# One packed register load a page, a subtraction on VectorE, maxima ahead of scores, and routing in uneven chunks

**Profile.** How to read it: one execution, slowest core, us unless ns; L and a number is a source line. 1 busy time by engine, 2 the same in 40 slices (tenths; PEclk the granted TensorE clock), 3 DMA queues, 4 the chain that set the end, 5 groups by cost and what they waited for, 6 DMA issues and landing times. The chain is left out here.

```text
span 1722.2 us, 46263 instructions
## 1 busy us (share of the span) xinstructions
PE 1339.9 (78%) x16924; PEld 976.7 (57%) x16924; DVE 1312.4 (76%) x2731; ACT 1227.6 (71%) x2099; POOL 946.3 (55%) x1166
## 2 busy tenths in 40 slices
PE   1799999847776766764899999999868528888886
PEld 0577777624444444443666666666668426666664
DVE  7799999847888888886789999999827815555553
ACT  1799999878787788761888888888757415555553
POOL 1465655427777787783333334343314757776775
PEclk9999999989999999996999999999956669999999
DMA  9400000090000000000000000000001222222210
GB/s 315 126 4 4 3 4 4 3 286 1 1 1 1 1 1 1 1 1 19 2 3 3 3 3 18 24 22 21 3 1 51 95 82 81 77 79 78 80 54 20
DMA packets 64218, 67.88 MB, mean 39 GB/s; under 512 B 14091, under 2 KB 59663, under 8 KB 64016
## 3 DMA queue, kind: packets, MB, share of 16 engines
q1 hardware_dynamic: 54208, 47.96, 9.4%
q0 software_dynamic: 7440, 17.06, 2.8%
q10 hardware_dynamic: 2368, 0.02, 0.1%
HBM read 35.14 MB, written 32.88 MB: 39 GB/s over the span
## 5 line engine op out<-in xcount | busy, mean ns | idle before, releaser
L775 ACT ACTIVATE a_exp<-a_score_t 128x1024 f32<-128x1024 f32 x256 | 263.3, 1028 | 38.8 <-PE a_score_t L566 37.9
L1160 POOL TENSOR_TENSOR b_hidden<-b_hidden,b_shifted 128x508 f32<-128x508 f32 x128 | 161.8, 1264 | 118.0 <-DVE b_hidden L1010 117.8
L840 POOL TENSOR_TENSOR a_split<-ctx,a_split 128x256 f16<-128x256 f32 x64 | 43.0, 672 | 271.0 <-ACT a_split L794 271.0
L1167 POOL TENSOR_TENSOR b_hidden<-b_hidden,b_scales 128x512 f32<-128x512 f32 x128 | 168.3, 1319 | 2.3 <-ACT b_scales L1142 2.3
L941 PE MATMUL b_hid<-b_x_turned,w1t 128*128 128x512 f16 x512 | 138.3, 395 | 26.6 <-DVE b_hidden L1010 23.3
L697 DVE TENSOR_REDUCE a_neg_max<-a_score 128x8 f16<-128x1024 f32 x128 | 155.9, 1218 | 2.5 <-PE a_score L551 1.9
L694 DVE TENSOR_REDUCE a_maxes<-a_score 128x8 f32<-128x1024 f32 x128 | 155.4, 1214 | 0.2
L1345 PE MATMUL e_bank<-e_wt,e_turned 128*128 x1092 | 151.1, 280 | 0.1
L806 ACT ACTIVATE a_k_turned<-a_turn 128x1024 f16<-128x1024 f16 x128 | 130.7, 1021 | 5.6 <-PE a_turn L601 5.6
L1010 DVE SCALAR_TENSOR_TENSOR b_hidden<-b_hid,taps,b_hidden 128x508 f32<-128x508 f32 x128 | 94.7, 740 | 51.8 <-ACT b_shifted L1122 51.8
L963 PE MATMUL b_peaks<-ident,b_hidden 128*128 128x128 f32 x512 | 84.0, 288 | 57.5 <-ACT b_hidden L1102 49.0
(11 more groups left out here) (244 smaller groups left out, 3978.2 us busy)
## 6 DMA issues: line engine op xcount, KB each, us to landing
e_rows<-blank SPq DMA_DIRECT2D x1, 12012.0 KB, 38.7
e_page<-e_rows SPq DMA_DIRECT2D x91, 132.0 KB, 2.1
x<-in_x SPq DMA_DIRECT2D x3, 2048.0 KB, 18.5
ctx<-in_ctx SPq DMA_DIRECT2D x1, 4096.0 KB, 26.9
a_q_turned<-a_neg_max_t SPq DMA_DIRECT2D x256, 2.0 KB
ctx<-in_ctx SPq DMA_DIRECT2D x1, 3072.0 KB, 16.4
a_exp<-in_L_ffn_w SPq DMA_DIRECT2D x2, 1024.0 KB, 9.0
x<-in_x SPq DMA_DIRECT2D x1, 1536.0 KB, 16.1
```

The lines of the kernel that those rows point to most:

```text
L775: nc.scalar.activation(exp32[:, u % 2, 2 * p:2 * p + 2, :], score_t[:, :].rearrange("p (g n) -> p g n", g=2), ACT.Exp, scale=DH ** -0.5 / ...
L1160: nc.gpsimd.tensor_tensor(dst, dst, shifted[:, c % 2, :].rearrange("p (t k) -> p t k", k=P)[:, :, 0:P - 1], ALU.add).then_inc(conv_ok, 1)
L1167: nc.gpsimd.tensor_tensor(h, h, scales[:, (u - back) % 2, :], ALU.mult).then_inc(mult_ok, 1)
```

**Timings so far.**

| what | value |
|---|---|
| median of 3 runs | 1724.06 us (1722.15 to 1724.6) |
| the profiled execution: its time, its span | 1723.98 us, 1722.2 us |
| mean granted TensorE clock | 0.939 of full speed |
| PE (matmul) busy | 1339.9 us, 78% |
| DVE (VectorE) busy | 1312.4 us, 76% |
| ACT (ScalarE) busy | 1227.6 us, 71% |
| POOL (GpSimd) busy | 946.3 us, 55% |
| second attention ends, routing begins | about 1257 us |
| last scatter of the routing issued | about 1399 us |
| page loop | about 1400 us to the end |

**Task.**

```python
x = x + tanh(g_xattn[1]) * xattn1(layernorm(x), ctx)      # 16 heads, relu projections, softmax
h = layernorm(x)
scores = sigmoid(h @ gate_weight.T)                        # 8 experts in 4 groups
choice = scores + bias
# the two best groups are kept, then the two best experts in them
topk_idx  = top_k(where(in_best_groups, choice, 0), 2)
topk_w    = scores[topk_idx] / (scores[topk_idx].sum(-1) + 1e-20)
for e in range(8):
    y += combine_w[e] * ((silu(h @ gate_proj[e].T) * (h @ up_proj[e].T)) @ down_proj[e].T)
x = x + tanh(g_ffn[1]) * y
```

**Modification.** The two expert offsets of a page are packed into one 32-bit word, read with one register load and taken apart by mask and shift; the load moves from the head of a step to just ahead of the activation transposes of the step before. The weights are separate tensors for each part and half. The low half of a page's tokens is computed on VectorE, no longer on GpSimd. In the second attention TensorE turns the maxima ahead of the first scores, and VectorE takes the layer-norm statistics one step later and after the copy of the maxima. The routing takes five chunks of 8, 16, 16, 16 and 8 tiles; in a chunk's array of classes the blank tile moves from the last place to the first, and the counts with it.

```diff
-CHUNKS = TILES // CT
+SIZES = (8, 16, 16, 16, 8)
+CHUNKS = len(SIZES)
+PACK = 11
...
-    FL, STATS = VL + 1, VL + (2 if layer else 3)
+    FL, STATS = VL + 1, VL + 3
...
-                    if run_scores:
-                        do_scores(i - SL, uS, 0)
                     if run_exps and layer:
                         if inside(i - 2, TILES):
                             reach(pe, ql_ok, i - 1)
                         turn_maxima(i - EL, uE)
+                    if run_scores:
+                        do_scores(i - SL, uS, 0)
...
                         nc.vector.tensor_copy(neg_max_t[:, uE % 2, :], neg_turned).then_inc(m_copied, 1)
+                    if layer and inside(i - STATS, TILES):
+                        take_stats(i - STATS)
...
-                    if layer and inside(i - STATS, TILES):
-                        take_stats(i - STATS)
...
-        wt = sb("wt", [P, 2, DC, EXPERTS * 2 * P], F16)
-        down_t = sb("down_t", [P, 2, EXPERTS * D], F16)
+        wt = [[sb(f"wt{part}{c}", [P, EXPERTS * 2 * P], F16) for c in range(DC)] for part in range(2)]
+        down_t = [sb(f"down_t{part}", [P, EXPERTS * D], F16) for part in range(2)]
...
-                    wide = (CT + 1) * CLASSES
-                    nc.tensor.matmul(place_ps[:, 0:wide], tri[:, :], hot[:, :, :].rearrange("p t c -> p (t c)"), start=True, stop=False,
-                                     skip_group_check=True)
-                    for t in range(CT):
-                        n = CT - t
-                        last = nc.tensor.matmul(place_ps[:, (t + 1) * CLASSES:wide].rearrange("p (t c) -> p t c", c=CLASSES), ones[:, :],
-                                                hot[:, t:t + 1, :].broadcast_to([P, n, CLASSES]), start=False, stop=(t == CT - 1),
                                                 skip_group_check=True)
+                    n = SIZES[j]
+                    nc.tensor.matmul(place_ps[:, 0:(n + 1) * CLASSES], tri[:, :], hot[:, 0:n + 1, :].rearrange("p t c -> p (t c)"),
+                                     start=True, stop=False, skip_group_check=True)
+                    for t in range(n):
+                        last = nc.tensor.matmul(place_ps[:, 0:(t + 1) * CLASSES].rearrange("p (t c) -> p t c", c=CLASSES), ones[:, :],
+                                                hot[:, t + 1:t + 2, :].broadcast_to([P, t + 1, CLASSES]), start=False, stop=(t == n - 1),
+                                                skip_group_check=True)
...
+                        j, k = part_of[q + 2]
+                        if j and k == min(4, SIZES[j] // 2 - 1):
+                            places(j - 1)
...
+                def load_experts_of(g):
+                    pe.wait_ge(page_in[g % PR], 16 * (g // PR + 1))
+                    both = pe.value_load(page[0:1, g % PR, FIRST:FIRST + 1].bitcast(I32))
+                    chosen[g] = [both & ((EXPERTS - 1) * D), (both >> PACK) & ((EXPERTS - 1) * D)]
+
...
-                                                        wt[:, wpart, d, bass.ds(chosen[k], D)], start=(n == 0 and d == 0 and k == 0),
+                                                        wt[wpart][d][:, bass.ds(chosen[k], D)], start=(n == 0 and d == 0 and k == 0),
...
-                                                    down_t[:, wpart, bass.ds(chosen[k], D)], start=(n == 0 and k == 0),
+                                                    down_t[wpart][:, bass.ds(chosen[k], D)], start=(n == 0 and k == 0),
...
                 chosen = {}
+                load_experts_of(0)
                 for s in range(PAGES + 3):
                     if inside(s, PAGES):
-                        pe.wait_ge(page_in[s % PR], 16 * (s // PR + 1))
-                        chosen[s] = [pe.value_load(page[0:1, s % PR, FIRST + k:FIRST + k + 1].bitcast(I32), min_val=0, max_val=(EXPERTS - 1) * D)
-                                     for k in range(TOP)]
                         turn_tokens(s)
                     if inside(s - 1, PAGES):
                         first_products(s - 1, chosen[s - 1])
                     if inside(s - 3, PAGES):
                         second_products(s - 3, chosen[s - 3])
+                    if inside(s + 1, PAGES):
+                        load_experts_of(s + 1)
                     if inside(s - 2, PAGES):
                         turn_acts(s - 2)
...
-                    then(nc.vector.tensor_scalar(here[:, :, FIRST - D:FIRST - D + TOP].bitcast(I32), pair[:], float(D), None, ALU.mult))
+                    then(nc.vector.scalar_tensor_tensor(out=both[:, :, 0], in0=both[:, :, 1], scalar=float(2 ** PACK), in1=both[:, :, 0],
+                                                        op0=ALU.mult, op1=ALU.add))
+                    then(nc.vector.tensor_scalar(here[:, :, FIRST - D].bitcast(I32), both[:, :, 0], float(D), None, ALU.mult))
...
-                    if j + 1 < CHUNKS:
+                    if j < 3:
                         make_low(j)
...
+                def low(g):
+                    dve.wait_ge(high_ok, g + 1)
+                    nc.vector.tensor_tensor(parts[:, g % 2, 1, :], centred[:, g % 2, :], parts[:, g % 2, 0, :], ALU.subtract).then_inc(low_ok, 1)
+
                 centre(0)
+                low(0)
                 for s in range(PAGES + 4):
                     if inside(s, PAGES):
                         copy_tokens(s)
...
                     if inside(s - 4, PAGES):
                         add_input(s - 4)
+                    if inside(s + 1, PAGES):
+                        low(s + 1)
                     if inside(s - 1, PAGES):
                         activate(s - 1)
...
-                def low(g):
-                    pool.wait_ge(high_ok, g + 1)
-                    nc.gpsimd.tensor_tensor(parts[:, g % 2, 1, :], centred[:, g % 2, :], parts[:, g % 2, 0, :], ALU.subtract).then_inc(low_ok, 1)
...
-                low(0)
                 for s in range(PAGES + 4):
                     if inside(s - 2, PAGES):
                         low_acts(s - 2)
-                    if inside(s + 1, PAGES):
-                        low(s + 1)
```

More of the change, by code:

```diff
@@ L1214, in turned_to @@
             if n < 2:
-                return wt[:, part, c, :].rearrange("p (e w k) -> p e w k", e=EXPERTS, w=2)[:, :, n, :]
-            return down_t[:, part, :].rearrange("p (e c k) -> p e c k", e=EXPERTS, c=DC)[:, :, c, :]
+                return wt[part][c][:, :].rearrange("p (e w k) -> p e w k", e=EXPERTS, w=2)[:, :, n, :]
+            return down_t[part][:, :].rearrange("p (e c k) -> p e c k", e=EXPERTS, c=DC)[:, :, c, :]
         normed = sb("normed", [P, NR, 2 * D])
@@ L1255, in expert_stage @@
         in_ps, both_ps, a_ps, out_ps = banks[0:2], banks[2:4], banks[4:6], banks[6:8]
-        pairs = CT // 2
+        first_tile = [sum(SIZES[:j]) for j in range(CHUNKS + 1)]
         last_pair = TILES // 2
+        part_of = [(j, k) for j in range(CHUNKS) for k in range(SIZES[j] // 2)]
+        assert max(SIZES) <= CT and first_tile[CHUNKS] == TILES
         with nc.Block() as block:
@@ L1282, in logits_pair @@
                 def logits_pair(q):
-                    j, k = q // pairs, q % pairs
+                    j, k = part_of[q]
                     pe.wait_ge(t_copied, q + 1)
@@ L1320, in _ @@
                     logits_pair(q)
-                    if q >= pairs and q % pairs in (1, 4):
-                        turn_expert(q // pairs - 1, (1, 4).index(q % pairs))
+                    j, k = part_of[q]
+                    if 1 <= j <= 3 and k in (1, 4):
+                        turn_expert(j - 1, (1, 4).index(k))
                     if q + 2 < last_pair:
                         turn_pair(q + 2)
-                    if q + 2 >= pairs and (q + 2) % pairs == 4:
-                        places((q + 2) // pairs - 1)
+                        j, k = part_of[q + 2]
+                        if j and k == min(4, SIZES[j] // 2 - 1):
+                            places(j - 1)
                 places(CHUNKS - 1)
@@ L1396, in make_low, with compare @@
                     nc.vector.scalar_tensor_tensor(out=lo[n], in0=raw[n], scalar=WS, in1=hi[n], op0=ALU.mult, op1=ALU.subtract).then_inc(lo_made, 1)
-                def compare(values, ahead, n):
+                def compare(values, ahead, n, count):
                     h, at = n // 2, 0
                     while h:
-                        v = values[:, :, :].rearrange("p t n -> p (t n)").rearrange("p (b s k) -> p b s k", s=2, k=h)
-                        a = ahead[:, :, at:at + h].rearrange("p (b s i) k -> p b s i k", s=2, i=h)
-                        shape = [P, CT * n // (2 * h), h, h]
+                        v = values[:, 0:count, :].rearrange("p t n -> p (t n)").rearrange("p (b s k) -> p b s k", s=2, k=h)
+                        a = ahead[:, 0:count * n, at:at + h].rearrange("p (b s i) k -> p b s i k", s=2, i=h)
+                        shape = [P, count * n // (2 * h), h, h]
                         for own in range(2):
@@ L1409, in choose_groups @@
```

(95 more changed lines are left out.)

**After the run.** Run time went down by 3.7%.

The changed kernel takes 1657.79 us (median of 4 runs, 1651.48 to 1660.11) against 1723.11 us before (1720.5 to 1724.6): a ratio of 0.9626, 95% interval 0.9607 to 0.9644, 65 us less.

The account below looks back on a forecast made before the run. The prediction took TensorE's own instruction stream to bound the page loop. From 1724 us it took 41 us off for the page loop (0.45 us a page) and added 1 us for the routing: 1684 us, range 1655 to 1710.

Parts of the forecast that it names:

- TensorE's issue idle bounds the page, and it belongs to the register loads: Page loop: only issue ends TensorE's idle time, 46.2 us over 83 token transposes, 0.56 us each, where two register loads stand.
- Half of the gap stays, since half of the loads stay: Page loop, before the token transposes: one load left, mask and shift new; half the gap saved, 0.28 us, 25 us over 91 pages.
- The load's place ahead of the activation transposes: Page loop: the one remaining load is put ahead of the activation transposes; no size of its own.
- Separate weight tensors save at most 14 us on the first products: Page loop, twelve first products: separate weight tensors may save an address step, at most 0.15 us a page or 14 us.
- the forecast's strongest way to a slower kernel: Page loop: mask and shift worked out anew at each of 18 products, 0.05 us each, 1755 us; chance of slower 0.07.
- The subtraction on VectorE was given nothing, because the chain had slack: Page loop: subtraction on VectorE leaves that engine idle time and shortens a chain that had slack; no saving counted.
- The attention at 0 us: Second attention: maxima and scores only swap places; VectorE's idle 0.34 us waits for split transposes that start no earlier; 0 us.
- The routing loses 0 to 3 us, since later chunks set the end: Routing: first index comes sooner, but later chunks set the end and one chunk is added; 0 to 3 us lost, 1 counted.

**Why the prediction was right in its direction and range, and which steps of it were wrong.**

Outright: the page loop got 59 us shorter because two limits that stood almost level were taken away together. One was a pair of register loads with checks of their bounds, which held TensorE's instruction stream 1.29 us a page (from the first load to the next instruction behind the checks) and idled the engine 0.56 to 0.65 us of it; the one packed load holds the stream 0.36 us, which the work queued before it covers. The other was a chain through VectorE and GpSimd that locks into 3.2 us a page once VectorE's centring of the tokens meets a scatter's issue and the subtraction of the activations on GpSimd. With two loads put back alone the kernel took 1708.1 us; with the low half put back on GpSimd alone it took 1698.3 us; the changed kernel takes 1657.8 us and the kernel before 1723.1 us. About 9 us more came from the second attention, and the routing cost 2.5 us. That the time lies in the range of the forecast, 3 us above its lower end, is in part luck: the saving was put at 40 us and was 65.

- **TensorE's issue idle bounds the page, and it belongs to the register loads: right.** With two loads put back at the new place the idle time moved there with them, 0.65 us a page. (That nothing but issue ended TensorE's idle time was read a little too strictly: one wait of 1.0 us for GpSimd stood beside the 46.2 us.) The Trainium skill, DMA: Bandwidth & Descriptors, section "Latency and other measured facts", gives a floor of some 600 ns for a tensor load. The trace agrees in size where the value is asked for at once: a load and the check of its bounds held the stream 0.64 us (half of 1.29); a lone load whose value is used later held it 0.36 us.
- **Half of the gap stays, since half of the loads stay: wrong, and the largest miss.** The forecast took the idle time as so much for each load. But it is only what the loads hold TensorE's stream beyond the work that is already queued. Two loads with bounds held it 1.29 us, of which 0.65 us were idle, so the queue covered 0.64; one load held it 0.36 us, less than that, and left no issue idle ahead of the transposes. The bounds were part of the cost: two loads without them held the stream 0.82 us. That run idled 0.68 us all the same, because a check at every product left nothing queued. Whether one load with bounds, or two without behind a full queue, would be hidden was not tried.
- **The load's place ahead of the activation transposes: no effect.** Put back at the head of the step, one packed load gave 1655.8 us, the same time. The prediction named the move without giving it a term of its own.
- **Separate weight tensors save at most 14 us on the first products: they did, and mask and shift took it back.** Up to the second products the twelve took 1.48 us a page before and 1.52 us after (means, 1420 to 1620 us); with two loads put back, and so no mask and shift, they took 1.32 us. In the kernel before, the second to the eighth started 0.124 to 0.129 us apart, each behind an address instruction of 0.05 us; in the changed kernel that instruction takes 0.03 us and the fourth to the twelfth start 0.11 us apart, but mask and shift stand at the first two, and the second starts 0.22 us after the first, the third 0.16 us after that. So mask and shift are worked out once a page, and not anew at each of the 18 products, as the forecast's strongest way to a slower kernel had it. The tensors were not put back alone.
- **The subtraction on VectorE was given nothing, because the chain had slack: wrong.** The slack was measured at a page of 3.38 us. With TensorE's gap gone the page falls toward 2.6 us, other operations meet, and without the move the chain sets 3.2 us: 40 us lost. That it is the meeting, not the low half's own length, a run with the two subtractions swapped shows: low half on GpSimd, activations on VectorE, 1657.0 us.
- **The attention at 0 us: wrong by 9 us.** The forecast said that the split's transposes start no earlier. From the value products to these transposes a step took 1.50 us in the kernel before, with the scores first (1207.43 to 1208.93), and 1.38 us in the changed kernel, with the maxima first (1207.14 to 1208.52), and the usual step fell from 6.58 to 6.47 us. The trace before had the 0.2 us of issue idle between the value products and the scores, 12.2 us over 59 steps; it was not weighed. With the scores put back first alone the kernel took 1664.2 us.
- **The routing loses 0 to 3 us, since later chunks set the end: right, 2.5 us.** The first scatter started at 1289.9 us, 39 us into the stage where it was 52 us; but GpSimd then stood idle 19.7 us for the second chunk and 2.2 us for the third. In all the stage took 2.5 us longer.

The sum, 41 us of the page loop, was thus made of terms of the wrong size. The single load gave more than was thought, tensors and mask together nothing, and a part that was priced at zero had to be there for the rest to count.

What holds the centring is contention between VectorE and GpSimd, as the rows show: it takes 0.40 us alone and 1.18 us in the locked pages, where it begins 0.32 us before GpSimd has issued a scatter and ends 0.15 us after the subtraction that follows that issue at once. The Trainium skill, GPSIMD Engine Reference, section "Specifications", says that GpSimd shares its SBUF interfaces with VectorE and contends with VectorE's instructions in a 2-port mode or with two SBUF inputs. That the two hinder each other the trace agrees with (0.40 against 1.18 us). The centring has one tensor input in SBUF; whether it ran in a 2-port mode, and which port it is, no run shows.

**What to carry to other kernels.**

Price a stall of the instruction stream by what it exceeds: compare the time that the stream is held with the work that is queued on the engine. Here 1.29 us held left 0.65 us idle, and 0.36 us left none, so a price for each load was wrong. Before giving a part of a change zero for slack, recompute the slack at the page length that the other parts lead to, and look at which operations of VectorE and GpSimd would then overlap. Parts that stand almost level have to be undone one by one from the finished kernel: either one put back took 40 to 50 us of the 59.

**What the runs showed of the hardware that was not expected.**

- TensorE works on its queue while a register load holds its instruction stream: one load held it 0.36 us and idled the engine nowhere, at two places in the step; two with checks of their bounds held it 1.29 us and idled the engine 0.65 us.
- A loop of engines can have two steady paces with the same code: with the low half on GpSimd, pages took about 2.7 us until one page came 0.65 us late from DRAM, and 3.2 us in nearly all pages from then on, with the centring at 1.18 us.
- Which of the two loses in such a meeting changes with a few tenths of a us: where GpSimd's subtraction started 0.12 us into the centring, the centring took 0.41 us and the subtraction 0.81 us; where the centring began 0.32 us before the end of a scatter's issue, it took 1.18 us and the subtraction 0.69 us.
- Register offsets without known bounds cost far more than the loads: a check at each of the 18 products of a page, and 132 us more than with bounds (1840.5 against 1708.1 us).
